# Language-model tower on one core: the conv gets buffers of its own and runs a stage earlier, and the normalised tiles are turned on TensorE

## The edit

The conv's tanh result gets two buffers, and the split halves of `h` lie in them instead of in the residual's memory, so the residual gather waits only for the statistics of the block before. The conv of a block is moved forward: tiles 0 and 1 of the conv of block n + 2 are done during block n's down matmuls, and tiles 2 and 3 of block n + 1 beside block n's mix. The quantised values go where the low part of the activation comes later, in eight slots instead of two. The float32 `xn` is turned by TensorE into a PSUM bank, and `xn_hi` and `xn_lo` read that bank and write the matmul's operand; TensorE does the four turns between the last mix tile and the first two down tiles. The diff, cut to its core:

```diff
-        th = sb("th", [P, DI], f32)
+        th = sb("th", [P, 2, DI], f32)
-        quant = sb("quant", [P, 2, 2, BT], i16)
+        hh = th[:, :, :].rearrange("p s c -> p (s c)").bitcast(f16).rearrange("p (s w c) -> p s w c", s=2, w=2)
+        quarter = [pf[0][:, i, :] for i in range(2)]
-        def h_half(m, t, part):
-            return (hh0 if isinstance(m, int) and m < 2 else hh)[:, t % 2, part, :]
+        def quant(p):
+
+            return a_t[:, 1, 2 * p:2 * p + 2, :].bitcast(i16)
 
         @block.sync
 ...
             for t in range(TT):
-                turn_xn(0, t)
-            for t in range(TT):
                 turn_h(1, t)
-            for b in range(NB - 1):
+            for n in range(1, NB):
+                if n + 1 < NB:
+                    for t in range(TT):
+                        turn_h(n + 1, t)
                 for t in range(TT):
-                    turn_xn(b + 1, t)
-                for t in range(TT):
-                    if b + 2 < NB:
-                        turn_h(b + 2, t)
-                    store(b, t)
+                    store(n - 1, t)
             for t in range(TT):
                 store(NB - 1, t)
 ...
-                elif n == 1:
-                    pool.wait_ge(h1_done, t + 1)
-                elif t % 2 == 0:
-
-                    pool.wait_ge(h_turned[TT // 2 + t // 2], 32 * (n + 1))
+                else:
+                    pool.wait_ge(h1_done, TT * (n - 1) + t + 1)
                 rows(resid[:, t, :], tok_rows, 0, TT * n + t, gathered[t])
 
             def h_lo(m, t):
                 pool.wait_ge(h_hi_done, TT * m + t + 1)
-                nc.gpsimd.tensor_tensor(h_half(m, t, 1), zbuf[:, t % 2, :], h_half(m, t, 0), ALU.subtract).then_inc(h_lo_done, 1)
+                nc.gpsimd.tensor_tensor(hh[:, t % 2, 1, :], zbuf[:, t % 2, :], hh[:, t % 2, 0, :], ALU.subtract).then_inc(h_lo_done, 1)
 
             def layer_rstd(n, t):
 ...
-            gather_gate(2, 0)
             for t in range(TT):
                 gather_residual(1, t)
+
+            def tile_follows(m, t):
+
+                g = TT * m + t + 1
+                gather_taps(g // TT, g % TT)
+                gather_gate(g // TT, g % TT)
+                h_lo(m, t)
+                gather_z((g + 1) // TT, (g + 1) % TT)
+
+            for t in range(1, TT):
+                tile_follows(1, t)
+            for t in range(2):
+                tile_follows(2, t)
 
             for m in range(2, NB):
                 n = m - 1
-                gather_taps(m, 1)
+                more = m + 1 < NB
+                gather_taps(m, 3)
                 layer_rstd(n, 0)
-                gather_gate(m, 1)
+                if more:
+                    gather_taps(m + 1, 0)
                 layer_rstd(n, 1)
+                gather_gate(m, 3)
+                h_lo(m, 2)
+                if more:
+                    gather_z(m + 1, 0)
                 layer_rstd(n, 2)
-                gather_taps(m, 2)
+                if more:
+                    gather_gate(m + 1, 0)
+                h_lo(m, 3)
+                if more:
+                    gather_z(m + 1, 1)
                 layer_rstd(n, 3)
-                h_lo(m, 0)
-                gather_z(m, 2)
-                h_lo(m, 1)
-                gather_z(m, 3)
-                gather_gate(m, 2)
-                gather_taps(m, 3)
-                h_lo(m, 2)
-                gather_gate(m, 3)
-                if m + 1 < NB:
-                    gather_z(m + 1, 0)
-                h_lo(m, 3)
-                if m + 1 < NB:
-                    gather_z(m + 1, 1)
-                    gather_taps(m + 1, 0)
-                    gather_gate(m + 1, 0)
                 for t in range(TT):
                     gather_residual(m, t)
+                if more:
+                    for t in range(2):
+                        tile_follows(m + 1, t)
             for t in range(TT):
                 layer_rstd(NB - 1, t)
 
 ...
-                if t >= 1 or not isinstance(m, int) or m >= 1:
-                    act.wait_ge(u_done, TT * m + t)
-                nc.scalar.activation(th[:, :], zbuf[:, t % 2, :], ACT.Tanh, scale=0.5).then_inc(tanh_done, 1)
+
+                if t >= 2:
+                    act.wait_ge(h_turned[t - 2], 32 * (m + 1))
+                elif not isinstance(m, int) or m >= 1:
+                    act.wait_ge(h_turned[t + 2], 32 * m)
+                nc.scalar.activation(th[:, t % 2, :], zbuf[:, t % 2, :], ACT.Tanh, scale=0.5).then_inc(tanh_done, 1)
 
             def h_hi(m, t):
                 act.wait_ge(h_done, TT * m + t + 1)
-                if t >= 2:
-                    act.wait_ge(h_turned[t - 2], 32 * (m + 1))
-                elif not isinstance(m, int):
-
-                    act.wait_ge(h1_done, TT * m)
-                elif m == 1:
-                    act.wait_ge(h_turned[t + 2], 32)
-                nc.scalar.activation(h_half(m, t, 0), zbuf[:, t % 2, :], ACT.Copy).then_inc(h_hi_done, 1)
+                nc.scalar.activation(hh[:, t % 2, 0, :], zbuf[:, t % 2, :], ACT.Copy).then_inc(h_hi_done, 1)
 
             def xn_hi(n, t):
-                act.wait_ge(xn_done, TT * n + t + 1)
-                if t >= 2:
-                    act.wait_ge(xn_turned[t - 2], 32 * (n + 1))
-                nc.scalar.activation(xn_part[:, t % 2, 0, :], xn[:, t % 2, :], ACT.Copy, scale=S_XN).then_inc(xn_hi_done, 1)
+                act.wait_ge(xn_turned, TT * n + t + 1)
+                nc.scalar.activation(xn_t[:, 0, :, t * P:(t + 1) * P], quarter[t % 2].rearrange("p (k v) -> p k v", k=KD),
+                                     ACT.Copy, scale=S_XN).then_inc(xn_hi_done, 1)
 
             def quantise(b, p):
                 act.wait_ge(f1_ready, NP * b + p + 1)
-                if p >= 2:
-                    act.wait_ge(gelu_done, 2 * (NP * b + p) - 2)
-                nc.scalar.activation(quant[:, p % 2, :, :], pf[p % 2][:, :, :], ACT.Copy,
+                nc.scalar.activation(quant(p), pf[p % 2][:, :, :], ACT.Copy,
                                      scale=QUANT / (S_XN * S_W)).then_inc(quant_done, 1)
 
             def gelu(b, p):
                 act.wait_ge(quant_done, NP * b + p + 1)
-                nc.scalar.activation(a_t[:, 0, 2 * p:2 * p + 2, :], quant[:, p % 2, :, :], ACT.Gelu_apprx_tanh,
+                nc.scalar.activation(a_t[:, 0, 2 * p:2 * p + 2, :], quant(p), ACT.Gelu_apprx_tanh,
                                      scale=1.0 / QUANT).then_inc(gelu_done, 1)
                 if p >= 2:
                     act.wait_ge(a_lo_done, NP * b + p - 1)
-                nc.scalar.activation(act32[:, p % 2, :, :], quant[:, p % 2, :, :], ACT.Gelu_apprx_tanh,
+                nc.scalar.activation(act32[:, p % 2, :, :], quant(p), ACT.Gelu_apprx_tanh,
                                      scale=1.0 / QUANT).then_inc(gelu_done, 1)
 
 ...
-                    h_hi(1, 1)
-                if p in (2, 4):
-                    tanh(1, p // 2 + 1)
-                if p in (3, 5):
-                    h_hi(1, p // 2 + 1)
-
-            with act.Fori(0, NB - 2) as b:
-                n = b + 1
-                m = b + 2
-                tanh(m, 0)
+                if p % 2 == 1:
+                    g = TT + 1 + p // 2
+                    h_hi(g // TT, g % TT)
+                    tanh((g + 1) // TT, (g + 1) % TT)
+            h_hi(2, 1)
+
+            def conv_and_norm(n, tail, head):
+                m = n + 1
                 xn_hi(n, 0)
+                if tail:
+                    tanh(m, 2)
                 xn_hi(n, 1)
-                tanh(m, 1)
+                if tail:
+                    h_hi(m, 2)
+                    tanh(m, 3)
                 xn_hi(n, 2)
+                if tail:
+                    h_hi(m, 3)
                 xn_hi(n, 3)
-                h_hi(m, 0)
-                h_hi(m, 1)
-                for t in range(2, TT):
-                    tanh(m, t)
-                    h_hi(m, t)
+                if head:
+                    for t in range(2):
+                        tanh(m + 1, t)
+                        h_hi(m + 1, t)
+
+            def activate(n):
                 for p in range(NP):
                     quantise(n, p)
                     gelu(n, p)
-            for t in range(TT):
 ...
                 dve.wait_ge(gathered[t], 16 * (n + 1))
-                if t % 2 == 0 and not isinstance(n, int):
-
-                    dve.wait_ge(h_turned[TT // 2 + t // 2], 32 * (n + 1))
                 dve.wait_ge(y_ready, TT * n + t + 1)
                 row = h1[:, bass.ds(slot + t, 1), :]
                 nc.vector.scalar_tensor_tensor(row, pm[t % 2][:, :].unsqueeze(1), 1.0 / (S_H * S_W), resid[:, t:t + 1, :],
@@ -618,14 +596,15 @@
             def layer_norm(n, slot, t):
                 dve.wait_ge(rstd_done, TT * n + t + 1)
                 if t >= 2:
-                    dve.wait_ge(xn_hi_done, TT * n + t - 1)
+                    dve.wait_ge(xn_turned, TT * n + t - 1)
```

(168 more changed lines are left out.)

6 lines of the change are left out of this document (removed).

## What the kernel has to compute

```python
def tok(ids, emb_table, norm_weight, proj_weight):
    e = rms_norm(emb_table[ids], norm_weight, 1e-6)          # 512 wide
    return rms_norm(einsum('bsd,ed->bse', e, proj_weight), None, 1e-6)

def attn(x, w_in, w_out, conv_w, conv_b, D):                 # x: layernorm of tok
    xi, gate = split(einsum('btc,dc->btd', x, w_in), 2)      # 1024 wide each
    xc = causal_depthwise_conv(xi, conv_w, taps=4) + conv_b
    return einsum('btd,cd->btc', silu(xc) * D * silu(gate), w_out)

def ffn(x, W1, W2):                                          # W1: 2048 x 512, W2: 512 x 2048
    q = clip(round(einsum('bsd,fd->bsf', x, W1) / 0.1), -2**15, 2**15 - 1)
    return einsum('bsf,df->bsd', gelu(q * 0.1), W2)

h = tok(ids, ...)
h = h + attn(layernorm(h), ...)
h = h + ffn(layernorm(h), W1, W2)
```

## Where the time went without the edit

| | |
|---|---|
| time, median of 3 (lowest to highest) | 1463.53 us (1455.05 to 1471.25) |
| the profiled execution: its own time | 1448.01 us |
| its span in the trace | 1446.2 us |
| mean granted TensorE clock, share of full | 0.953 |
| busy in the span: TensorE matmul | 1275.2 us (88%) |
| VectorE | 804.3 us (56%) |
| GpSimd | 685.2 us (47%) |
| ScalarE | 586.0 us (41%) |
| tap gathers, issue to landing, median | 6.3 us |
| transposing DMAs, issue to landing, median | 3.5 us |

### Its profile

One profiled execution on the slowest core, in us unless ns is written; L12 is line 12 of the kernel. 1 busy time (PEld: TensorE's weight loads), 2 busy tenths in 40 slices (PEclk: granted clock), 3 DMA queues, 4 the chain that ended last, 5 costly groups with the idle time before them and its releaser, 6 DMA issues.

```text
span 1446.2 us, 15748 instructions
## 1 busy us (share of the span) xinstructions
PE 1275.2 (88%) x5682; PEld 565.7 (39%) x5682; DVE 804.3 (56%) x862; ACT 586.0 (41%) x615; POOL 685.2 (47%) x592
## 2 busy tenths in 40 slices
PE   6045896999999798999999899999979799999999
PEld 2012342444444343444444343444434344444444
DVE  2686654655646465564657565564647456465321
ACT  1362613517271442617162443627153261716142
POOL 1775664365555535554554635454543445463000
PEclk9567998999999999999999999999999999999999
DMA  8997789485766939585775949585794948575100
GB/s 325 376 348 196 212 199 198 145 229 169 202 202 156 239 113 239 170 222 167 200 235 137 264 123 236 176 219 167 188 231 99 220 160 224 167 191 157 37 22 30
DMA packets 269132, 274.38 MB, mean 190 GB/s; under 512 B 212404, under 2 KB 212532, under 8 KB 267063
## 3 DMA queue, kind: packets, MB, share of 16 engines
q0 software_dynamic: 51200, 184.57, 39.5%
q1 hardware_dynamic: 217910, 89.57, 27.8%
HBM read 204.08 MB, written 19.67 MB: 155 GB/s over the span
## 4 chain that ended last, share of the span: by engine, by line
PE 30%; POOL 18%; DMA 16%; DVE 16%; issue 8%; ACT 6%; DVEq 5%; ACTq 0%; SPq 0%
PE pf L784 23%; DMA gbuf<-gate_rows,ids 11%; DVE zbuf L591 7%; POOL resid L341 6%; PE py L798 4%; POOL tapbuf L298 4%; DVEq L613 4%; POOL rstd L347 3%; DVE zbuf L602 3%; POOL veps L345 2%; ACT quant L479 2%; DMA zbuf<-tap_rows,ids 2%; ACT resid L467 2%; DVE bn L614 2%; DVE zbuf L596 2%
## 5 line engine op out<-in xcount | busy, mean ns | idle before, releaser
L784 PE MATMUL pf<-xn_t,w1t 128*128 128x512 f16 x2048 | 460.1, 386 | 61.4 <-ACT quant L479 46.8
L798 PE MATMUL py<-w2t,a_t 128*128 128x512 f16 x2048 | 455.4, 384 | 35.5 <-DVE out_sb L638 35.5
L769 PE MATMUL pm<-wot,h_t 128*128 128x512 f16 x1536 | 342.7, 385 | 57.0 <-DMA h_t<-h 42.1
L591 DVE TENSOR_TENSOR zbuf<-zbuf,tapbuf 128x1024 f32<-128x1024 f32 x192 | 254.6, 1326 | 162.7 <-DMA zbuf<-tap_rows,ids 106.8
L298 POOL DMA_INDIRECT tapbuf<-tap_rows,ids x192 | 230.5, 1201 | 240.0 <-DVE zbuf L591 192.5
L784 PEld LDWEIGHTS pf<-xn_t,w1t 128*128 128x128 f16 x2048 | 202.0, 99 | 316.7 <-ACT quant L479 55.2
L798 PEld LDWEIGHTS py<-w2t,a_t 128*128 128x128 f16 x2048 | 201.3, 99 | 287.0 <-DVE out_sb L638 42.4
L632 DVE TENSOR_TENSOR a_t<-act,a_t 128x1024 f16<-128x1024 f32 x128 | 156.8, 1225 | 276.4 <-ACT act L488 276.4
L769 PEld LDWEIGHTS pm<-wot,h_t 128*128 128x128 f16 x1536 | 151.9, 99 | 245.7 <-issue 57.4
L456 ACT ACTIVATE th<-zbuf 128x1024 f32<-128x1024 f32 x64 | 67.6, 1057 | 387.8 <-DVE zbuf L591 387.8
L341 POOL TENSOR_TENSOR resid<-zbuf,resid 128x1024 f16<-128x1024 f32 x56 | 125.5, 2240 | 169.9 <-ACT resid L467 169.4
(11 more groups left out here) (64 smaller groups left out, 409.4 us busy)
## 6 DMA issues: line engine op xcount, KB each, us to landing
out_dram<-out_sb SPq DMA_DIRECT2D x64, 256.0 KB, 5.6
a_t<-in_L_ffn_W_dram SPq DMA_DIRECT2D x8, 1024.0 KB, 10.0
w2t<-in_L_attn_w_in_dram SPq DMA_DIRECT2D x4, 1024.0 KB, 14.9
tapbuf<-tap_rows,ids POOLq DMA_INDIRECT x192, 6.3
h<-in_L_attn_conv_w_dram SPq DMA_DIRECT2D x1, 2048.0 KB, 15.9
a_t<-in_L_attn_w_out_dram SPq DMA_DIRECT2D x2, 1024.0 KB, 23.3
xn_t<-act SPq DMA_TRANSPOSE x128, 3.5
h_t<-resid SPq DMA_TRANSPOSE x112, 3.5
```

The lines of the kernel that those rows point to most:

```text
L591: nc.vector.tensor_tensor(zt, zt, tapbuf[:, j - 1, :], ALU.add).then_inc(tap_added, 1)
L769: mm = nc.tensor.matmul(pm[t % 2][:, :], h_t[:, s, k, t * P:(t + 1) * P], wot[:, w, k, :], start=(k == 0 and s == w), stop=(k == KI - 1 an ...
L784: mm = nc.tensor.matmul(pf[p % 2][:, j, :], w1t[:, w, k, cols], xn_t[:, s, k, :], start=(k == 0 and w == s), stop=(k == KD - 1 and (w, s) ...
L798: mm = nc.tensor.matmul(py[t % 2][:, :], a_t[:, s, k, tile], w2t[:, w, k, :], start=(k == 0 and s == w), stop=(k == KF - 1 and (s, w) == p ...
```

## Forecast, written ahead of the run

TensorE was taken to bound the steady loop, its matmuls holding 1275 of 1446 us. The terms 61 + 102 + 28 - 75 - 8 gave +108 us, about 1571 on 1463.5 or 1556 on 1448; forecast 1562 us, range 1510 to 1605.

## On the chip

Change in run time: +6.6%.

The changed kernel took 1559.24 us (median; 1554.25 to 1567.97), the kernel before 1467.39 us in the same comparison (1455.05 to 1489.65). The ratio is 1.066, with a 95% interval of 1.057 to 1.076: the change costs some 92 us by these medians. One of the four executions of the kernel before, the one of 1489.65 us, was in a slower state of the chip, and the ratio leaves it out; without it the median before is 1463.53 us and the change costs 96 us.

A forecast was written before the change was run, and what follows sets the result against it.

The forecast's parts named there:

- TensorE's idle wait between the turns of tiles 2 and 3: After turn 2, TensorE waits about 7.3 us for tile 3 in fourteen blocks with a conv tail: 102 us.
- The turning itself: On TensorE, 64 tiles of four float32 transposes, priced from the eight of the setup: about 61 us.
- The wait before the last mix tile: On VectorE, add_taps of conv tile 3 precedes tile 1's statistics, delaying the last mix matmul: 2 us per block, 28 us.
- What the change returns: TensorE's waits on ScalarE's quantising and VectorE's read-out: 75 of 82 us in the loop come back.
- Another 8 us at the first block: Up matmuls lose 14.5 us once to the first transposing DMAs; 8 us of it come back.
- the two waits: TensorE's wait for turn 3, 102 us, and the later release of the last mix matmul, 28 us.
- the side: The changed kernel is slower, chance 0.88; within 1% 0.05, faster 0.07.

The follow-up runs named there:

- the other runs with the conv moved: Changed kernel with: turn of tile 3 later, 1486.76 us; every tile turned twice, 1582.64; reciprocal root of tile 3 earlier, 1548.41; that plus `h_lo` waiting for normalising, 1519.23.

## Review

### Why the prediction was right

**The main cause was the one forecast: TensorE's idle wait between the turns of tiles 2 and 3.** A turn is the transposing of one normalised tile of 128 tokens on TensorE; a block has four, and a block's time is taken from its up matmuls to those of the next. The prediction read from the new orders that tile 3's turn stands behind `h_hi` and `h_lo` of a conv tile and a gather, all of which begin only when tile 2 has been turned, and priced it at 7.3 us in 14 blocks. The trace shows 6.62 us in 13 blocks and 5.25 us in one, 91 us against the 102 us forecast. That this wait is most of what the change costs was shown by moving it: with the second down matmul put between the two turns, and no work taken away, the kernel took 1486.8 us instead of 1559.2 us, and a block 83.0 us instead of 88.6 us, as against 83.2 us before the change. The 23 us that this kernel still takes more than the one before come mainly from the first two blocks, told below.

**The turning itself was priced too high.** The forecast took 240 ns for a float32 transpose from the eight of the setup, 61 us in all. In the blocks, four of them between running matmuls go through in 0.44 us, 110 ns each, at a granted clock of 1.00; only tile 3's, behind the wait and at a granted clock of 0.50, take 0.90 us. Turning every tile twice added 23 us. With the turns alone put into the kernel before, it took 18 us more by the medians and 23 us by the ratio, and 1.8 us more a block.

**The wait before the last mix tile came as forecast, somewhat smaller.** VectorE has to sum the taps of conv tile 3 before it makes the statistics that release this mix tile; 28 us were forecast for 14 blocks, and the trace has 22 us (50.5 us in all, less 11.5 and 17.4 us that fall before the third mix tiles of blocks 0 and 1).

**What the change returns was about right in the loop and wrong at the start.** Before, TensorE waited 82 us: 35.5 us for VectorE's read-out of the down matmuls and 46.8 us for ScalarE's quantising of the up matmuls. Of these 75 us were forecast to come back; 71 us did, all of the first and 35.7 us of the second. Another 8 us at the first block did not come: the first up matmuls started 6.7 us later. That start is no firm figure: it lies between 137.8 and 151.4 us in the other runs with the conv moved.

**Two things were left out of the sum.** One is the clock: after each wait the granted clock of the 23 us behind it is 0.92, and the 96 down matmuls take 22.2 us instead of 20.7 us, some 20 us in 14 blocks. The other is the first two blocks, 30 us longer from the first up matmuls to those of block 1: five tiles of the conv are now done beside the first up matmuls, where the kernel before had three, and the statistics of block 1 stand behind them on VectorE. The timeline of the changed kernel there:

```profile
186.23 10.52 PE L752 MATMUL pm<-wot,h_t 128*128 128x512 f16 x48
...
205.85 1.22 DVE L583 TENSOR_TENSOR zbuf<-gbuf,zbuf 128x1024 f32<-128x1024 f32 x1
...
209.51 3.96 DVE L572 TENSOR_TENSOR zbuf<-zbuf,tapbuf 128x1024 f32<-128x1024 f32 x2 [0.36 <-DMA tapbuf<-tap_rows,ids]
...
213.39 0.68 DVE L589 SCALAR_TENSOR_TENSOR h<-pm,resid 128x512 f32 x1
...
214.13 8.08 PE L752 MATMUL pm<-wot,h_t 128*128 128x512 f16 x24 [17.38 <-DVE h L589]
```

TensorE ends the second mix matmul at 196.8 and starts the third at 214.13, after 17.38 us, when VectorE has got through the taps of two further conv tiles, a silu and a gate, and made `h1` of the first tile at 213.39. That the conv's move brings the 30 us is borne out by the runs: with the turns alone put into the kernel before, this stretch takes 94.2 us (94.8 us before), and in the four other kernels with the conv moved 123 to 130 us. Which step of it is to blame was read from the trace and not tried by a run.

So the mechanism and the side were right, and so was the total, 1562 us against 1559 us, but the total is in part luck, since errors cancel in it: some 38 us too much for the turns and 17 us too much for the two waits, against 20 us of clock, 30 us of first blocks and 15 us at the start left out or taken with the wrong sign. Some of these sizes overlap: put together they come to some 120 us, where 111 us were measured between the traces and 96 us by the medians. Taken apart by block, the changed kernel is the kernel before (83.2 us) plus 1.8 us for turning on TensorE, minus 2.0 us that the conv's move returns once its order is mended, plus 5.7 us for the wait that the order made. Each of these is a difference of two traced executions, and that of the kernel before ran 15.5 us under its median, 1 us a block; so the 5.7 us are clear, and the 1.8 and 2.0 us are rough. Over the whole kernel the mended move returns nothing: 1486.8 us against 1481.5 us with the turns alone, since the first two blocks take back what the others gain.

### What to carry to other kernels

When work is moved forward, write down for each engine what stands in its list between two steps of the chain that bounds the kernel; a step that another engine's list holds up is a wait for the bounding engine, though the work that holds it up has no part in the chain (6.62 us a block here). The mend was an order as well: put a piece of the bounding engine's own work where it would wait, and then look for the next reader that this lets fall behind (here VectorE's read-out of the second down tile, 2.4 us a block). And price an operation from a place where it runs at the clock and in the company that it will have: four transposes took 0.44 us between running matmuls here and 0.90 us behind a wait.

### What the runs showed of the hardware

VectorE's normalising (`tensor_scalar`, 128x512 float32) took 2.34 us when a GpSimd `tensor_tensor` had started 0.05 us before it, and 0.55 us otherwise; taking the GpSimd operation out of its way by an added wait saved 2.4 us a block. Of these, 1.8 us are TensorE's wait before it turns tile 3, and 0.4 us the down matmuls behind that wait (22.3 us for 96 instead of 22.7, on average). In the changed kernel the same is to be seen one tile earlier, where the silu of a conv tile on VectorE takes 2.32 us beside GpSimd's `h_lo` of the tile before it (1.25 us is its median):

```profile
763.13 2.12 POOL L323 TENSOR_TENSOR th<-zbuf,th 128x1024 f16<-128x1024 f32 x1 [1.66 <-ACT th L444]
764.01 2.32 DVE L577 SCALAR_TENSOR_TENSOR zbuf<-th,zbuf 128x1024 f32<-128x1024 f32 x1 [1.20 <-ACT th L440]
```

Four float32 transposes of 128x128, back to back between matmuls at a granted clock of 1.00, the upper level of 2.4 GHz, hold TensorE for 0.44 us (from the start of tile 1's turn to the start of the down matmuls behind it, in every block of the changed kernel). Behind the wait of 6.62 us the same four took 0.90 us (775.94 to 776.84 in the block in the middle), at a granted clock of 0.50, the lower level of 1.2 GHz. The two stretches (us, TensorE busy and its instructions, the other engines, granted clock, DMA share, GB/s):

```profile
760.80:761.40 0.60, 0.60 (x7) 0.52 (x5) 0.53 (x1) 0.00 (x0) 0.60 (x1) 1.00 0.12 48
775.90:777.00 1.10, 1.06 (x5) 1.00 (x6) 0.00 (x0) 0.00 (x0) 0.87 (x1) 0.50 1.07 186
```

Idle stretches of 2.4 us went with slower matmuls in some cases: in the kernel with tile 3's turn later, the 32 down matmuls behind such a wait took 8.77 us in 5 of 13 blocks (granted clock 0.81 in one of them) and 7.08 us in the others (1.00 in one of them).
